# Three tasks of one-hot columns moved behind the group norm's variance in the tail of a decoder layer

## What was changed

In VectorE's list of the tail, the three onehot tasks (columns of batches 0, 1 and 2) stand behind var and ahead of the projections' tasks. They stood on both sides of mean: one ahead of it, two between mean and var. No task is added or dropped, and the lists of the other engines are as they were.

```diff
     "dve": [
-        ... ("stat", 2), ("stat", 3), ("onehot", 0),
-        ("mean", 0), ("onehot", 1), ("onehot", 2), ("var", 0), ("project", 0), ("project", 1), ("project", 2), ("project", 3), ("top", 0),
+        ... ("stat", 2), ("stat", 3), ("mean", 0),
+        ("var", 0), ("onehot", 0), ("onehot", 1), ("onehot", 2), ("project", 0), ("project", 1), ("project", 2), ("project", 3), ("top", 0),
```

More of the change, by code:

```diff
@@ L333 @@
     "dve": [
-        ("drain", 0), ("drain", 1), ("drain", 2), ("drain", 3), ("drain", 4), ("drain", 5), ("drain", 6), ("stat", 2), ("stat", 3), ("onehot", 0),
-        ("mean", 0), ("onehot", 1), ("onehot", 2), ("var", 0), ("project", 0), ("project", 1), ("project", 2), ("project", 3), ("top", 0),
+        ("drain", 0), ("drain", 1), ("drain", 2), ("drain", 3), ("drain", 4), ("drain", 5), ("drain", 6), ("stat", 2), ("stat", 3), ("mean", 0),
+        ("var", 0), ("onehot", 0), ("onehot", 1), ("onehot", 2), ("project", 0), ("project", 1), ("project", 2), ("project", 3), ("top", 0),
         ("choose", 0), ("gate", 0), ("rank", 0), ("rows", 0), ("last_hid", 0), ("last_hid", 1), ("last_hid", 2), ("last_hid", 3), ("last_down", 0),
```

## What the kernel has to compute

```python
out = jnp.einsum('bhts,bhsd->bhtd', diff, v).transpose(0, 2, 1, 3)
mean = jnp.mean(out, axis=(1, 3), keepdims=True)      # over all time steps of one head
var = jnp.var(out, axis=(1, 3), keepdims=True)
out = (out - mean) * jax.lax.rsqrt(var + EPS)
...
return out.reshape(B, T, 2 * H * DH) * (1.0 - LAMBDA_INIT) @ Wo
...
x = _layernorm(x + attention(x), axis=-1)
topk_vals, topk_ids = jax.lax.top_k(x @ router_w.T, 1)    # routed by token, K = 1
x = _layernorm(x + routed + shared, axis=-1)
```

## Baseline

| what | value |
|---|---|
| median of 3 runs | 714.77 us (712.8 to 715.72) |
| the profiled execution: its own time, span | 717.7 us, 715.9 us |
| TensorE busy, whole span | 607.4 us (85%) |
| VectorE, ScalarE, GpSimd busy | 517.6, 480.0, 257.0 us |
| TensorE's granted clock, 500.0 to 524.5 us | 1.00 |
| the same, 524.5 to 527.4 and 527.4 to 532.7 us | 0.54, 0.50 |
| the same, 532.7 to 538.2 us | 0.50 |
| the same, 538.2 to 540.9 us | 0.97 |
| TensorE busy, 582.0 to 640.0 us | 58.00 of 58.00 us |
| longest wait of TensorE after 545 us | 1.2 us |

### Its profile

How to read it: one execution, slowest core, us unless ns; L and a number is a source line. 1 busy time by engine, 2 the same in 40 slices (tenths; PEclk the granted TensorE clock), 3 DMA queues, 4 the chain that set the end, 5 groups by cost and what they waited for, 6 DMA issues and landing times.

```text
span 715.9 us, 14461 instructions
## 1 busy us (share of the span) xinstructions
PE 607.4 (85%) x4810; PEld 424.3 (59%) x4810; DVE 517.6 (72%) x1284; ACT 480.0 (67%) x1460; POOL 257.0 (36%) x371
## 2 busy tenths in 40 slices
PE   6738777789788999978899879899948989999993
PEld 3325434455564467556457656645735579999993
DVE  2849999949899997989999788998843514433442
ACT  2559999979997899998789988887833111111110
POOL 0045633113478312148731100010001146666653
PEclk9879999999999999999999978999968999999998
DMA  4479101990001569000048950000000666777620
GB/s 155 99 188 185 31 1 34 190 160 2 1 8 38 104 119 201 8 1 28 26 97 136 231 165 2 30 30 2 1 30 0 221 238 231 254 259 265 225 75 1
DMA packets 48234, 72.93 MB, mean 102 GB/s; under 512 B 6519, under 2 KB 38141, under 8 KB 46336
## 3 DMA queue, kind: packets, MB, share of 16 engines
q1 hardware_dynamic: 42416, 64.52, 35.5%
q0 software_dynamic: 3312, 6.31, 2.6%
q10 hardware_dynamic: 2432, 1.18, 0.8%
HBM read 58.08 MB, written 16.65 MB: 104 GB/s over the span
## 4 chain that ended last, share of the span: by engine, by line
PE 53%; DVE 21%; ACT 12%; issue 6%; DMA 5%; POOL 1%; SPq 1%; POOLq 0%; ACTq 0%; DVEq 0%
PE banks_ps L1203 11%; ACT w_exp L1341 8%; DVE mneg L1541 7%; PE banks_ps L996 5%; PE banks_ps L975 5%; DVE w_exp L1571 4%; PE pv_ps L1012 3%; PE banks_ps L949 3%; PE banks_ps L1214 3%; PE pv_ps L1214 3%; PE banks_ps L1124 3%; PE banks_ps L968 2%; PE banks_ps L1051 2%; PE banks_ps L1088 2%; DVE diff L1571 2%
## 5 line engine op out<-in xcount | busy, mean ns | idle before, releaser
L1341 ACT ACTIVATE w_exp<-banks_ps,mneg 128x256 f32<-128x256 f32 (+3 forms) x512 | 271.0, 575 | 22.0 <-DVE mneg L1541 19.0
L1541 DVE TENSOR_REDUCE mneg<-banks_ps 128x1 f32<-128x384 f32 (+3 forms) x352 | 215.3, 634 | 29.8 <-PE banks_ps L977 28.6
L975 PE MATMUL banks_ps<-w_exp 96*128 96x256 bf16 (+3 forms) x512 | 130.6, 316 | 28.5 <-ACT w_exp L1341 20.3
L1341 ACT ACTIVATION_READ_ACCUMULATOR w_exp<-banks_ps,mneg 128x1 f32 x512 | 127.0, 250 | 0.0
L1571 DVE SCALAR_TENSOR_TENSOR w_exp<-w_exp,ratio 128x128 f32<-128x128 f32 (+3 forms) x172 | 97.2, 591 | 0.4
L975 PEld LDWEIGHTS banks_ps<-w_exp 96*128 96x128 bf16 x512 | 49.4, 103 | 72.2 <-ACT w_exp L1341 36.0
L996 PE MATMUL banks_ps<-ident,w_exp 128*128 128x128 f32 x429 | 71.4, 287 | 22.5 <-DVE w_exp L1571 7.4
L977 PE MATMUL banks_ps<-mask,identb 128*128 128x128 bf16 (+2 forms) x352 | 89.9, 255 | 0.0
L1203 PE MATMUL banks_ps<-tables,w_exp 128*128 128x128 f32 x736 | 85.9, 275 | 0.0
L1203 PEld LDWEIGHTS banks_ps<-tables,w_exp 128*128 128x128 f32 x736 | 84.1, 192 | 0.1
L996 PEld LDWEIGHTS banks_ps<-ident,w_exp 128*128 128x128 f32 x429 | 47.9, 147 | 41.9 <-DVE w_exp L1571 20.3
(11 more groups left out here) (175 smaller groups left out, 1170.5 us busy)
## 6 DMA issues: line engine op xcount, KB each, us to landing
w_exp<-w_up_in SPq DMA_DIRECT2D x23, 1024.0 KB, 5.2
w_exp<-q_parts SPq DMA_DIRECT2D x96, 128.0 KB, 7.2
work<-x_in SPq DMA_DIRECT2D x8, 512.0 KB, 9.0
w_exp<-w_down_in SPq DMA_DIRECT2D x8, 512.0 KB, 10.2
q_parts<-w_exp SPq DMA_DIRECT2D x6, 512.0 KB, 4.8
w_exp<-k_parts SPq DMA_DIRECT2D x18, 128.0 KB, 4.2
gated_rows<-work SPq DMA_DIRECT2D x4, 512.0 KB, 6.9
x2s_rows<-x SPq DMA_DIRECT2D x4, 512.0 KB, 8.7
```

Of the source, the lines that this page charges most:

```text
L975: nc.tensor.matmul(o[:, n], q_stack[0:KROWS, qt, (2 * g + s) * 4 + r + n, :], k_stack[0:KROWS, b % 2, 2 * g + s, 0:qt + 1, :], start=(n == ...
L1341: ins = nc.scalar.activation(probs[:, K % NPROB, s, n * w:(n + 1) * w], here[:, n * w:(n + 1) * w], ACT.Exp, bias=mneg[:, (2 * K + s) % 6, ...
L1541: nc.vector.tensor_reduce(out=mneg[:, (2 * K + s) % 6, 0:heads], in_=bank_of("bank", b, 2 * k + s)[:, 0:heads * w].rearrange("p (r k) -> p ...
```

## Measured

New time over old: 0.9964, so close to no change.

With the change the kernel takes 711.61 us (median of 21 runs, 708.47 to 714.4) against 714.65 us for the kernel before (21 runs beside them, 711.82 to 718.45). The ratio is 0.9964, 95% interval 0.9950 to 0.9979: 2.6 us less by the ratio, between 1.5 and 3.6 us (the ratio comes from runs taken side by side; the two medians alone differ by 3.0 us). The profiled execution took 712.79 us, with a span of 711.0 us.

The account below looks back on a forecast made before the run. It took the kernel, where the change acts, as bound by a chain of small steps passing between engines, none full. 714.77 us less 2.6 (earlier mean and variance) less 0.3 (clock) gave 711.9 us, range 709.6 to 714.4.

Parts of the forecast that it names:

- these two waits: VectorE's columns ahead of mean and variance: moving them starts the mean 0.6 us and the variance 2.0 us earlier, 2.6 us together.
- The mean's term: With the columns behind the variance, the mean starts as TensorE's average ends, near 525.1 us, 0.6 us earlier.
- ScalarE's centring: Moves up 0.6 us and ends near 528.0 us, before the scale is ready near 528.3 us, so takes nothing back.
- VectorE's wait of 7.07 us for the first projection: The moved columns, 4.2 us together, run there from about 527 to 531 us; the first projection ends near 534 us.
- The way to a slower kernel: GpSimd's power cannot proceed beside VectorE's columns and starts at 531.5 us, not 529.63: 716.7 us; chance of slower 0.07.
- the 0.3 us term: Projections start at half clock; a shorter gap ahead of them may give back some tenths more, counted as 0.3 us.

## Review

### Why the prediction was right, and where a term of it was not

**The main cause.** Twelve pairs of short VectorE instructions, 4.2 us in all, stood in the chain that leads from the attention's statistics over mean and variance to GpSimd's power, ScalarE's scaling of Wo and the first projection. Moving them behind the variance started the first projection 6.21 us after the last aggregation of the statistics instead of 8.73 us, 2.52 us earlier. The whole kernel gained 2.6 us (ratio 0.9964, 0.9950 to 0.9979). The prediction said 2.6 us from these two waits, 0.6 for the mean and 2.0 for the variance; the trace shows 0.53 and 1.99 us. The mean's term was 0.1 us too large because the average it waits for took 0.56 us where the trace of the kernel before had 0.46 us.

Times from the start of the last aggregation of the statistics, one trace each, and the whole kernel by the ratio of its runs:

| where the three column tasks stand | first projection | shared expert's last products | kernel against before |
|---|---|---|---|
| around the mean (before) | 8.73 us | 43.12 us | |
| behind the variance (the change) | 6.21 us | 41.49 us | 1.5 to 3.6 us less |
| one ahead of the mean, two behind the variance | 6.74 us | 41.27 us | 3.4 us less to 0.5 us more |
| all between mean and variance | 9.58 us | 45.12 us | 0.0 to 3.4 us more |

The first column follows the order of the tasks to within 0.2 us of what was expected. Behind it TensorE's clock adds its own differences.

**Its dose was confirmed.** With only two of the three tasks behind the variance the first projection stood at 6.74 us, and with all three between mean and variance at 9.58 us, later than in the kernel before, since VectorE then idles for the mean's average and does all columns after it. That last order took 716.39 us where the kernel before took 713.64 us beside it (ratio 1.0023, 1.0000 to 1.0047). What pays is that nothing stands ahead of the variance; an early mean alone pays nothing.

**Only 2.5 of the 4.2 us could be gained.** The columns had covered VectorE's waits for the two averages, 0.74 us each, which it now idles through; 4.2 less twice 0.74 is 2.7 us, near the 2.52 us of the trace. The prediction took this into account by summing from the ends of TensorE's averages instead of the columns' length. It also said that ScalarE's centring, which hangs on the mean, would take nothing back: the centring ended 0.43 us before ScalarE could start on the scale. A variance that came some 0.4 us earlier still would find the centring as the next bound (an estimate from that wait).

**The columns cost nothing in the new place.** The prediction put them into VectorE's wait of 7.07 us for the first projection. In the changed kernel's trace they ended at 527.92 us, and VectorE still waited 2.57 us. When they were made twice, VectorE's next step came 1.82 us late, TensorE's first transposition 1.34 us late, and the kernel lost 3.0 us against the changed one by the ratios (some 1.1 to 4.9 us): the free place has an end.

**The way to a slower kernel did not come.** The prediction gave a slower kernel a chance of 0.07. The way to it was that GpSimd's power could not run beside VectorE's unbroken columns, for 716.7 us. The power started 0.29 us after the variance and took 1.02 us, the same two numbers as without columns beside it. The Trainium skill, "SBUF — State Buffer", section "Who interferes with whom", says that VectorE's tensor_scalar operations can take a port pair which they share with GpSimd, when their operands meet the conditions, and that the later one then waits for the whole instruction. This trace shows no such wait between 32-element columns and the power, on either engine: the power began at 523.57 us and the first column at 523.59 us, and under it a new pair of columns began about every 0.35 us, as in the kernel before.

**The step that was not borne out** is the 0.3 us that a shorter gap ahead of the projections should give back through TensorE's clock. From the first projection to the first transposition the kernel before took 8.02 us after a gap of 5.46 us and the changed one 7.39 us after 3.48 us, which looks like it. But the kernel with the first task left ahead took 6.83 us after the same 3.48 us, and the one with all columns ahead of the variance took 7.56 us after 6.87 us. In these traces the length of the gap does not order the stretch. What TensorE does in the gap does bear on it: with eight unread products there the same stretch took 5.42 us. In the changed kernel's trace the clock took the tenths back later: the shared expert's first gate products ran at a granted clock of 0.57 against 0.70, and cost 1.2 us more. Nothing here shows a steady gain or loss of that kind. The mechanism of the 2.6 us is shown; that the total of 711.9 us met the measured 711.61 us to 0.3 us is in part luck, as the 0.3 us term has nothing behind it and the measured gain is itself known only to about 1 us.

### What to carry to other kernels

In a tail where engines hand small results round, the time is the sum of the hand-overs: order each engine's list so that whatever feeds another engine goes first, and put independent work into that engine's next long wait, with its length compared to the wait. A filler placed while a short answer is under way (0.74 us here) is free only as long as it is no longer than that answer takes: 1.4 us of columns in such a wait cost 0.53 us. A delay that makes TensorE idle may cost twice: in the one trace with 1.34 us of delay the gate products came 3.25 us later, as the router's small products ran at half clock there.

### What the runs showed of the hardware that was not expected

TensorE returned to full clock between 3.2 and 5.6 us after the first projection started, and the length of the gap ahead of it did not order these times: 3.2, 4.2 and 4.3 us after gaps of 3.5 us, 4.7 us after 6.87 us, 5.6 us after 5.46 us. The shared expert's first eight gate products lasted between 5.27 and 6.58 us in six traces, as part of them ran at half clock. With eight unread products in the gap the three projections took 5.42 us instead of 7.39 us, and the kernel 2.4 us less (some 0.4 to 4.3 us), though these products only filled the wait: they ran for 3.57 us, and the first projection started as early as without them.

VectorE's columns and GpSimd's steps hardly touched each other. In each of the four traces with columns behind the variance, only the column instruction under way as GpSimd's second short step began took longer, 0.26 us instead of 0.23 or 0.24 us.
